# Two-layer recurrent block with routed feed-forward: POOL's injects three units ahead, two of them in the second layer too, and the last body's end by halves

**Profiler page.** The page is one execution under the profiler, slowest core; times in us unless marked ns, Lnnn a source line. Parts: engine busy times, 40 slices in busy tenths (PEclk is TensorE's granted clock), DMA queues, the critical chain, the costliest instruction groups (busy, mean ns, idle before and its releaser), DMA issues.

```text
span 2311.3 us, 34384 instructions
## 1 busy us (share of the span) xinstructions
PE 1905.5 (82%) x10872; PEld 1383.9 (60%) x10872; DVE 2047.5 (89%) x1868; ACT 1527.2 (66%) x3026; POOL 1763.6 (76%) x836
## 2 busy tenths in 40 slices
PE   6687888878787888877699897987979989898785
PEld 3454655655565655555376675765767667676664
DVE  3499999999999899998898999998999999998994
ACT  4657574765757575664758768686686876868553
POOL 0469787886969778788967968878687786877864
PEclk9898998989899898989799898998989989899797
DMA  1344444444444444444456656665666665666673
GB/s 45 123 150 148 164 158 148 161 160 155 157 165 155 156 157 155 157 149 160 168 196 231 217 202 218 218 222 191 211 214 215 222 212 194 225 211 215 209 249 100
DMA packets 193981, 414.05 MB, mean 179 GB/s; under 512 B 21312, under 2 KB 105600, under 8 KB 193792
## 3 DMA queue, kind: packets, MB, share of 16 engines
q1 hardware_dynamic: 187744, 402.46, 50.9%
q0 software_dynamic: 4096, 8.40, 1.2%
q10 hardware_dynamic: 1952, 0.87, 0.1%
HBM read 387.14 MB, written 24.51 MB: 178 GB/s over the span
## 4 chain that ended last, share of the span: by engine, by line
PE 37%; issue 20%; POOL 20%; DVE 12%; ACT 9%; DMA 1%; ACTq 0%; POOLq 0%; DVEq 0%; SPq 0%
POOL weighted L993 11%; PE y_ps L938 8%; PE side_ps L493 7%; DVE hs L986 4%; DVE b_ps L971 4%; PE b_ps L920 4%; PE side_ps L392 3%; PE side_ps L500 3%; PE side_ps L382 2%; POOL dt L1034 2%; PE side_ps L1061 1%; PE side_ps L538 1%; PE side_ps L525 1%; POOL u L1025 1%; PE side_ps L561 1%
## 5 line engine op out<-in xcount | busy, mean ns | idle before, releaser
L993 POOL TENSOR_TENSOR weighted<-hs,c_sb 128x1024 f32<-128x1024 f32 x512 | 1235.7, 2418 | 417.6 <-DVE hs L986 342.5
L986 DVE TENSOR_TENSOR_SCAN hs<-decay,b_ps 128x1024 f32<-128x1024 f32 x480 | 1095.9, 2283 | 21.1 <-DVE b_ps L971 0.5
L971 DVE TENSOR_TENSOR b_ps<-u,b_ps 128x1024 f32<-128x1024 f32 x480 | 582.1, 1213 | 94.1 <-PE b_ps L920 60.8
L938 PE MATMUL y_ps<-ident,weighted 128*128 128x128 f32 x4096 | 602.7, 296 | 18.7 <-POOL weighted L993 17.1
L938 PEld LDWEIGHTS y_ps<-ident,weighted 128*128 128x128 f32 x4096 | 532.8, 155 | 101.9 <-POOL weighted L993 29.2
L954 ACT ACTIVATE decay<-dt,A 128x1024 f32<-128x1024 f32 x480 | 548.0, 1145 | 39.0 <-DVE hs L986 36.7
L920 PE MATMUL b_ps<-parts,spread 96*128 96x512 bf16 x960 | 316.6, 414 | 132.3 <-DVE hs L986 121.6
L493 PE MATMUL side_ps<-xnT,conv_mm 128*128 128x512 f32 x512 | 238.8, 610 | 1.5 <-ACT xl L606 0.8
L920 PEld LDWEIGHTS b_ps<-parts,spread 96*128 96x128 bf16 x960 | 85.0, 103 | 227.9 <-DVE hs L986 128.2
L493 PEld LDWEIGHTS side_ps<-xnT,conv_mm 128*128 128x128 f32 x512 | 96.2, 196 | 104.2 <-issue 97.9
L392 PE MATMUL side_ps<-block_xT,expert 128*128 128x128 f32 x960 | 145.7, 301 | 13.0 <-ACT block_y L406 12.4
(11 more groups left out here) (174 smaller groups left out, 2955.5 us busy)
## 6 DMA issues: line engine op xcount, KB each, us to landing
c_sb<-bc_rows SPq DMA_DIRECT2D x512, 512.0 KB, 3.8
expert<-in_experts SPq DMA_DIRECT2D x120, 578.0 KB, 3.9
decay<-bc_rows SPq DMA_DIRECT2D x32, 512.0 KB, 4.8
block_x<-sorted_x SPq DMA_DIRECT2D x120, 64.0 KB, 3.2
sorted_y<-block_y SPq DMA_DIRECT2D x120, 64.0 KB, 2.0
x_tok<-in_x SPq DMA_DIRECT2D x8, 512.0 KB, 4.5
x_back<-in_x SPq DMA_DIRECT2D x8, 512.0 KB, 5.3
x<-x_back SPq DMA_DIRECT2D x8, 512.0 KB, 3.2
```

The lines of the kernel that those rows point to most:

```text
L938: mm = pe.matmul(y_ps[:, cols], weighted[third(kr)][:, cols], ident[:, :], is_transpose=True, start=(layer == 1 and n == 0 and j % 4 == 0) ...
L971: dve.tensor_tensor(b_ps[k % 2][:, :], u[:, c, :], b_ps[k % 2][:, :], ALU.mult).then_inc(inject_ready, 1)
L986: dve.tensor_tensor_scan(hs[third(k)][:, :], decay[k % 4][:, :], b_ps[k % 2][:, :], 0.0, ALU.mult, ALU.add)\
L993: pool.tensor_tensor(weighted[third(k)][:, :], hs[third(k)][:, :], c_sb[k % 4][:, :], ALU.mult)\
```

**Timings so far.**

| what | value |
|---|---|
| median of 3 runs | 2311.48 us (2308.95 to 2314.54) |
| the profiled execution's own time | 2313.18 us |
| its span | 2311.3 us |
| busy: DVE / PE / POOL / ACT | 2047.5 (89%) / 1905.5 (82%) / 1763.6 (76%) / 1527.2 us (66%) |
| scans, DVE L986 | x480, mean 2283 ns, 1095.9 us |
| injects, DVE L971 | x480, mean 1213 ns, 582.1 us; idle before them 94.1 us |
| scans of POOL's injects, DVE L980 | x32, mean 2288 ns; idle before them 27.7 us |
| weighted, POOL L993 | x512, mean 2418 ns; idle before them 417.6 us |
| chain that ended last | PE 37%, issue 20%, POOL 20%, DVE 12%, ACT 9% |

**Reference program.**

```python
def step(h, inp):                       # one token; 256 channels x 16 states
    x_t, dt_t, B_t, C_t = inp
    dA = exp(dt_t[:, :, None] * A[None])
    h = h * dA + dt_t[:, :, None] * B_t[:, None, :] * x_t[:, :, None]
    y = einsum('bin,bn->bi', h, C_t)
    return (h, y)
# layer 0: y = (y + xl * D) * silu(gate); s = y @ out_w.T ; g: top 4 of 16 experts
# layer 1: y = layernorm(y * silu(xn @ W_right.T)) * ln_g + ln_b ; s = y @ W_out.T ; g: top 1 of 8 experts
x = x + s * silu(g)
```

**Change tried.** POOL makes the inject of unit k + 3 behind its product of unit k (before: k + 2), and SP issues the row of B ahead of the row of C of the same step. In the second layer the injects of units 19 and 23 are POOL's too. The last body has a plan of its own: outputs earlier, the mean and variance by DVE with bn_stats and bn_aggr instead of sixteen accumulating passes of ACT, and product, addition (by DVE, no longer by POOL) and store of each half of the tokens behind that half's output. The functions own_count and pool_count change their arithmetic for the second layer; the diff below leaves them out.

```diff
@@ the plan of the last body @@
+            [(3, "yT0", 0), (3, "yT1", 1), (4, "yT2", 0), (4, "yT3", 1), (5, "out0", 0), (6, "out1", 1)],
...
-            return 0 if layer_at(like + 1) == 0 else 1
+            return 2 if like == 2 * SEQS else 0 if layer_at(like + 1) == 0 else 1
...
-        S_GATE, S_SILU_X = (7, 2), (13, 12)
-        S_SILU_Z, S_MUL, S_ADD = (13, 19), 21, (10, 22)
+        S_GATE, S_SILU_X = (7, 2), (13, 12, 6)
+        S_SILU_Z, S_MUL, S_ADD = (13, 19, 6), 21, (10, 22, 6)
@@ def sp_back @@
-            if k == S_ADD[plan(like)] + 1:
+            if like == 2 * SEQS:
+                if k in (S_ADD[2], S_ADD[2] + 1):
+                    n = k - S_ADD[2]
+                    tiles = slice(4 * n, 4 * n + 4)
+                    sp.wait_ge(back_done, g + 1 + n)
+                    sp.dma_start(rows(x_dst[layer], s)[:, tiles, :], x_back[:, tiles, :]).then_inc(stored, 16)
+            elif k == S_ADD[plan(like)] + 1:
@@ which units are POOL's, and when it makes their inject @@
-        POOL_UNITS = (7, 11, 19, 23)
+        POOL_UNITS = ((7, 11, 19, 23), (19, 23))
...
-            return layer == 0 and k in POOL_UNITS
+            return layer is not None and k in POOL_UNITS[layer]
@@ def pool_inject_of @@
-            kp = k + 2
+            kp = k + 3
@@ def dve_back @@
+            last = B[1] == 2 * SEQS
+            if last and k == 2:
+                dve.wait_ge(y_taken, 2 * g + 2)
+                for j in range(TILES):
+                    i = dve.bn_stats(last_stats[:, j, :], zs[p][:, j, :])
+                i.then_inc(last_step, 1)
+                wait_apart(dve, last_step, 1)
+                for j in range(TILES):
+                    i = dve.bn_aggr(last_mv[:, j, :], last_stats[:, j, :])
+                i.then_inc(last_step, 1)
...
+                if last:
+                    tiles = slice(4 * n, 4 * n + 4)
+                    taken(dve, B, f"out{n}")
+                    dve.wait_ge(g_ready, g + 1)
+                    dve.tensor_tensor(sum_tok[:, tiles, :], sum_tok[:, tiles, :], g_tok[p][:, tiles, :], ALU.mult).then_inc(back_step1, 1)
+                    dve.wait_ge(back_step1, s + 1 + n)
+                    dve.wait_ge(x_back_in, 16 * (g + 1))
+                    dve.tensor_tensor(x_back[:, tiles, :], x_back[:, tiles, :], sum_tok[:, tiles, :], ALU.add).then_inc(back_done, 1)
-            if layer == 1 and k == S_MUL:
+            if layer == 1 and k == S_MUL and not last:
@@ def pool_back @@
-            if k == S_ADD[plan(B[1])]:
+            if k == S_ADD[plan(B[1])] and B[1] != 2 * SEQS:
@@ def act_back (the passes at k in (3, 4), (5, 6) and 7 get "and not last" as well) @@
+            if last and k == 4:
+                act.wait_ge(last_step, 2)
+                act.activation(out_r[:, :], last_mv[:, :, 1], ACT.Ln, bias=eps[:, 0:1]).then_inc(back_act, 1)
+                act.wait_ge(back_act, 2 * s + 1)
+                act.activation(out_r[:, :], out_r[:, :], ACT.Exp, scale=-0.5).then_inc(back_act, 1)
@@ body of SP @@
+                    sp_b_row(sp, g, k, like % 2, layer_at(like))
                     sp_core(sp, g, k, like % 2, like)
-                    sp_b_row(sp, g, k, like % 2, layer_at(like))
```

More of the change, by code:

```diff
@@ L170, in build @@
         shift_col = hs[0][:, P:P + CH * P].rearrange("p (c d) -> p c d", c=CH)
+        last_stats, last_mv = sb("last_stats", [P, TILES, 6]), sb("last_mv", [P, TILES, 2])
         out_mean = sb("out_mean", [P, TILES])
@@ L218, in build @@
         back_step1, back_done = sem("back_step1"), sem("back_done")
+        last_step = sem("last_step")
         back_act = sem("back_act")
@@ L233, in build @@
             [(3, "yT0", 1), (5, "yT2", 1), (8, "yT1", 1), (10, "yT3", 1), (13, "out0", 1), (15, "out1", 1)],
[1 row of a table added]
         ]
-        AT = [{n: k for k, n, _ in FRONT[f] + BACK[f]} for f in range(2)]
-        AFTER_B = [{0, 1, 2, 3, 4, 13, 15, 17, 19, 21, 23, 25}, {0, 1, 3, 8, 14, 15, 16, 17, 22, 23}]
+        AT = [{n: k for k, n, _ in (FRONT[f] if f < 2 else []) + BACK[f]} for f in range(3)]
+        AFTER_B = [{0, 1, 2, 3, 4, 13, 15, 17, 19, 21, 23, 25}, {0, 1, 3, 8, 14, 15, 16, 17, 22, 23}, set()]
         BLOCKS_AFTER_B = {14, 15, 20, 21, 22}
@@ L854, in c_count, with pool_done, pool_count @@
             return 16 * (g * (UNITS // 4) + k // 4 + 1)
-        POOL_UNITS = (7, 11, 19, 23)
+        POOL_UNITS = ((7, 11, 19, 23), (19, 23))
         def by_pool(k, layer):
-            return layer == 0 and k in POOL_UNITS
+            return layer is not None and k in POOL_UNITS[layer]
         def own_count(g, k, layer):
[L864 to L871, removed]
+            n, more = len(POOL_UNITS[layer]), SEQS * (len(POOL_UNITS[0]) - len(POOL_UNITS[1]))
+            return g * (UNITS - n) + (k + 1 - len([m for m in POOL_UNITS[layer] if m <= k]) - (more if layer else 0))
+        def pool_done(g, k, layer):
+            n, more = len(POOL_UNITS[layer]), SEQS * (len(POOL_UNITS[0]) - len(POOL_UNITS[1]))
+            return g * n + (len([m for m in POOL_UNITS[layer] if m <= k]) + (more if layer else 0))
+        def pool_count(g, k, layer):
+            return pool_done(g, k, layer)
         pool_inject = decay[3]
@@ L890, in pool_inject_of @@
         def pool_inject_of(pool, g, k, layer):
-            kp = k + 2
+            kp = k + 3
             if by_pool(kp, layer):
                 c = kp // NS
-                if kp == POOL_UNITS[0]:
+                if kp == POOL_UNITS[layer][0]:
                     pool.wait_ge(u_ready, g + 1)
-                pool.wait_ge(b_row_in, 16 * pool_count(g, kp))
+                pool.wait_ge(b_row_in, 16 * pool_count(g, kp, layer))
                 pool.tensor_tensor(pool_inject[:, :], u[:, c, :], pool_inject[:, :], ALU.mult).then_inc(pool_inject_ready, 1)
@@ L977, in dve_scan @@
                 at_least(dve, weighted_ready, third_used(g, k))
-                dve.wait_ge(pool_inject_ready, pool_count(g, k))
-                dve.wait_ge(pool_decay_ready, pool_count(g, k))
+                dve.wait_ge(pool_inject_ready, pool_count(g, k, layer))
+                dve.wait_ge(pool_decay_ready, pool_count(g, k, layer))
                 dve.tensor_tensor_scan(hs[third(k)][:, :], b_ps[k % 2][:, :], pool_inject[:, :], 0.0, ALU.mult, ALU.add)\
@@ L1111, in act_back @@
                 act.activation(dt[p][:, c, t * HALF:(t + 1) * HALF], bank[:, :], ACT.Copy).then_inc(done, 1)
-            if layer == 1 and k in (3, 4):
+            last = B[1] == 2 * SEQS
+            if layer == 1 and k in (3, 4) and not last:
                 if k == 3:
@@ L1119, in act_back @@
                 i.then_inc(out_mean_ready, 1)
-            if layer == 1 and k in (5, 6):
+            if layer == 1 and k in (5, 6) and not last:
                 if k == 5:
@@ L1127, in act_back @@
                 i.then_inc(out_squares_ready, 1)
-            if layer == 1 and k == 7:
+            if last and k == 4:
[3 more added lines that the diff above has]
+                act.activation(out_r[:, :], out_r[:, :], ACT.Exp, scale=-0.5).then_inc(back_act, 1)
+            if layer == 1 and k == 7 and not last:
                 act.wait_ge(out_squares_ready, 2 * s + 2)
@@ L1194, in _ @@
             over_bodies(sp, body)
-            sp.wait_ge(stored, 16 * (2 * SEQS + 2))
+            sp.wait_ge(stored, 16 * (2 * SEQS + 3))
         @block.tensor
```

**Outcome.** Slower: a run takes 2.7% more time than it did.

| | before | after |
|---|---|---|
| median | 2311.36 us (2308.95 to 2314.54, 4 runs) | 2373.58 us (2368.99 to 2379.99, 4 runs) |
| ratio | | 1.0268, 95% interval 1.0253 to 1.0284 |
| span of the profiled execution | 2311.3 us | 2378.2 us |
| first scan to the second layer's first | 1060.2 us | 1072.2 us |
| second layer, first scan to the last one's end | 1121.6 us | 1186.4 us |

The change made the kernel slower by 62 us (2.7%). Of the 66.9 us between the two profiled executions 64.8 us were lost in the second layer and 12.0 us in the first, 2.4 us ahead of the first scan, and 12.3 us were won in the tail. The three stretches are read from the start times of the scans in the timelines.

What follows compares the result with a forecast made beforehand. VectorE (DVE) was taken to bound both layers, with a serial chain in the tail. Gains of 14 + 11 + 9 = 34 us, taken as 32 us for TensorE's order, gave 2279 us, range 2261 to 2297 us.

Steps and rivals of the forecast that it cites:

- the second layer, 11 us to be gained: Second layer: sixteen injects leave DVE, 19.4 us, for POOL, 38 us more work; a little over half counted, 11 us.
- The first layer, 14 us to be gained: First layer: injects three units ahead remove three quarters of the scans' 20.4 us of waits for POOL, less a little: 14 us.
- less a little that returns as later products of POOL: First layer: a small, unsized part of the saved scan waits comes back because POOL's products run later.
- The tail, 9 us to be gained: Tail: two-operation statistics, earlier outputs and DVE's addition by halves store the second half near 2298 us, 9 us less.
- The way to the other side: Second layer: POOL paces late bodies, its 38 us return as DVE waits; three-ahead only moves waits; about 2321 us; slower 0.03.

**Why the prediction was wrong.**

**The outcome, and its main cause.** The forecast was 2279 us, the measured time 2373.58 us against 2311.36 us before. The main cause is the row of B for the two injects that POOL got in each sequence of the second layer. SP issues its load behind an expert block's store and loads, whose waits have nothing to do with it: 6.4 us (unit 19) and 9.3 us (unit 23) after its buffer was free, and it took 5.4 us more to land (median). POOL, working in order, stood still for 104.5 us. This is shown by one edit: with that load moved ahead of the expert blocks, and POOL's work the same, the kernel took 2315.52 us, 58 us less; with these injects taken away, 2311.67 us.

**How 104.5 us of POOL's standing still became 62 us.** POOL is not the engine that sets the pace, so a part of it was slack. The rest came in two places of each sequence (means of the intervals between the starts of scans; the other intervals together came out 1.2 us shorter): the scan of unit 23 started 4.0 us later after that of unit 22 (7.5 in place of 3.5 us), and the scan of unit 27 5.3 us later after that of unit 26 (11.3 in place of 6.0 us). With the row's load moved ahead of the expert blocks these intervals were 4.5 and 7.1 us. The second is the same delay passed on, as the order of the programs and the waits show it. POOL's subtraction for the next sequence (L1024) came late; ACT waited for it with `mid`, 45.4 us in the second layer against 9.6 us before; ACT's relu of the expert block stood behind that; PE stood before the relu; and PE's row for unit 27 stood behind the block. In the timeline of one sequence after the change, from POOL's inject of unit 23 on:

```profile
2179.93 2.36 POOL L909 TENSOR_TENSOR decay<-u,decay 128x1024 f32<-128x1024 f32 x1 [8.59 <-DMA decay<-bc_rows]
...
2194.92 2.12 POOL L1024 TENSOR_TENSOR u<-proj_rows,parts 32x1024 f32<-32x1024 f32 x1
...
2197.07 1.06 ACT L628 ACTIVATE mid<-u 32x1024 bf16<-32x1024 f32 x1 [6.41 <-POOL u L1024]
...
2200.30 1.13 ACT L420 ACTIVATE keys<-side_ps,expert 128x128 f32<-128x128 f32 x4
...
2201.57 0.30 PE L387 MATMUL side_ps<-ident,block_x 128*128 128x128 f32 x1 [4.92 <-ACT keys L420]
...
2204.21 1.03 PE L932 MATMUL b_ps<-parts,spread 96*128 96x512 bf16 x2
...
2205.38 1.23 DVE L983 TENSOR_TENSOR b_ps<-u,b_ps 128x1024 f32<-128x1024 f32 x1 [5.53 <-PE b_ps L932]
```

The brackets give the idle time before and its releaser: 8.59 us of POOL, then 6.41 us of ACT, 4.92 us of PE and 5.53 us of DVE, one behind the other.

**The step that failed: the second layer, 11 us to be gained.** The prediction took 19.4 us of injects off DVE and weighed only POOL's 38 us of added work against POOL's idle time. It never asked when the inject's input would arrive. It knew from the diff that the row is loaded by SP, and the body of SP shows sp_blocks ahead of it. The measured term was 62 us of loss. The term was too large even with the row in time: the layer then took 1122.8 us, as without the injects (1123.7 us). Against the kernel without them, DVE's new wait was the one for the decay that ACT writes to PSUM for such a unit: 18.0 us, where there had been none; its waits for PE's rows were 55.0 against 52.5 us. ACT was late with it for unit 23 since other work stood ahead in its order, and not since the buffer was taken. The prediction gave this work of ACT no time. That part rests on the waits of two traces; no run took one of these waits away by itself.

**The first layer, 14 us to be gained.** The waits of scans for POOL's injects did go: 20.4 us before, none after. The gain did not come: at three units ahead the kernel took 11.8 us more than at two (2311.67 against 2299.88 us, both without injects by POOL in the second layer). The step that failed is "less a little that returns as later products of POOL". It was not POOL's products: PE's waits for them in that layer were 8.6 us at two ahead and 3.5 us at three. The inject of unit 11 now ran beside DVE's gate operations of unit 8, and a TENSOR_SCALAR of 128x8 elements took 1.88 us in place of 0.17 us in seven of the eight sequences, 11.9 us in all; PE, which waits for DVE further on, was late as well, and DVE's waits for PE's rows in that layer grew from 16.7 to 35.0 us. With unit 11 alone put back to two ahead the kernel took 2280.91 us, 30.8 us less. So with the other three injects three ahead it was 19 us faster than with all four at two ahead (2299.88 us), which is the way that was forecast. Their exact gain is open: in the traces the first layer was shorter by 10.8 or 19.1 us than in two kernels with all four at two ahead, and 5.5 us of the difference lay in the second layer, whose program was the same.

The Trainium skill, in "SBUF — State Buffer", section "Who interferes with whom", says that a DVE instruction in a 2-port mode contends with GpSimd for a shared port pair, that the first to start holds it for its whole instruction and that "the other fully blocks", and it lists tensor_scalar among the operations that can. The trace agrees: POOL's inject started at 531.42 us and was over at 533.82 us, DVE's operation started at 531.97 us and ended at 533.85 us. That this operation ran in such a mode no row shows.

**The tail, 9 us to be gained.** Right, and somewhat small: 34.0 us became 21.7 us in the traces, and the kernel with this part of the change and the new order of SP's issues alone took 2299.88 us against 2309.56 us, 9.7 us less. The statistics, 2.71 us on DVE for eight tiles, were done well ahead of the first output, and what held the first half then was no longer ACT's passes but the gather of g_tok and the SiLU behind it:

```profile
2370.36 1.06 ACT L691 ACTIVATE g_tok<-g_tok 128x1024 f32<-128x1024 f32 x1 [2.06 <-DMA g_tok<-sorted_y,slot_of]
...
2371.52 0.69 DVE L1116 TENSOR_TENSOR sum_tok<-sum_tok,g_tok 128x512 f32<-128x512 f32 x1 [2.28 <-ACT g_tok L691]
2372.24 0.69 DVE L1119 TENSOR_TENSOR x_back<-x_back,sum_tok 128x512 f32<-128x512 f32 x1
2372.85 1.12 DVE L1109 SCALAR_TENSOR_TENSOR sum_tok<-side_ps,out_r,bias_out 128x128 f32<-128x128 f32 x4
...
2374.01 0.69 DVE L1116 TENSOR_TENSOR sum_tok<-sum_tok,g_tok 128x512 f32<-128x512 f32 x1
2374.73 0.69 DVE L1119 TENSOR_TENSOR x_back<-x_back,sum_tok 128x512 f32<-128x512 f32 x1
```

**The way to the other side.** The prediction's strongest rival put the loss on POOL as the pacer of the second layer and had 2321 us. The sign was right and the cause was not: the same work of POOL with its row in time cost 3.9 us over none (2315.52 against 2311.67 us, with runs from 2308 to 2325 and from 2304 to 2317 us). The path that did lead to the loss, a transfer issued late by a queue that stands behind others' work, was among neither the terms nor the rivals, and a chance of 0.94 for faster left it no room.

**What to carry to other kernels.**

When work moves to an idle engine, cost its inputs before its busy time: find the instruction that issues each transfer it needs, and read what stands ahead of it in that queue's program order in every stage, not only in the stage where the same work already runs well. An engine in order that waits for such an input holds back everything behind it, and other engines pass the delay on, so move the cheap issue ahead of the issues that wait. When an operation of POOL is moved in time, look at which small operations of DVE it now runs beside.

**What the runs showed that was not expected.**

- One inject of POOL, moved by one unit, was worth 30.8 us over eight sequences (2311.67 to 2280.91 us), where the DVE operation beside it had grown by 11.9 us in all.
- A DVE operation of 128x8 elements took 172 ns, and 1.88 us where an operation of POOL of 2.4 us had started 0.5 to 0.6 us before. The scans and injects, with an operand in PSUM, did not grow: in the changed kernel a scan took 2283 ns on average beside an operation of POOL and 2279 ns without one, an inject 1213 and 1221 ns.
- The kernel before had the same: in the gate of the second layer DVE's COPY of 128x8 elements took 175 to 177 ns in five sequences and 1498, 2901 and 3044 ns in three, and each of these three ended 0.03 to 0.04 us after a product of POOL.
- The load of the 512 KB row took a median of 4.9 us from issue to landing, 5.3 and 5.9 us in the two cases behind an expert's 578 KB in the last sequence, and 6.6 us in the second layer where it was issued ahead of the expert blocks. Behind them, lateness of issue (6.4 and 9.3 us) was the larger part of its lateness.
